# Finer waits for a split table on TensorE, and a separate index transfer for the first gathered block

### What does this kernel compute?

```python
e = jnp.stack([tbl_f[ids[:, f]] for f in range(40)], axis=1)   # (512, 40, 32)
iidx, jidx = jnp.triu_indices(40, k=1)                          # 780 pairs
z = einsum('bpd,pde,bpe->bp', e[:, iidx], bilinear_matrices, e[:, jidx])
h = concatenate([z, dense_ctx], axis=1)                         # (512, 796)
h = maximum(h @ W_top1 + b_top1, 0)                             # 512
h = maximum(h @ W_top2 + b_top2, 0)                             # 256
y = h @ W_top3
```

### Which lines change?

TensorE no longer waits once per table part for the last third of the split. It waits for the table transfer ahead of the matmuls with the upper halves, for the rest ahead of those with the rest, and for the last third ahead of those with it, at the first chunk of each part. The index tile keeps only the 24 gathered fields, laid out by block; the 16 columns of the first gathered block (block 3) come in one transfer, the other 80 in a second one that is issued after three more loads, and GpSimd waits for it ahead of its second block.

```diff
+LOOKED_UP = [k for k in range(NK) if k not in OH_BLOCKS]
+LOOKED_UP_FIELDS = [ORDER[FB * k + u] for k in LOOKED_UP for u in range(FB)]
+IDX_FIRST = FB * BT
...
-        idx = sb("idx", [P, BT * F], I32)
+        idx = sb("idx", [P, len(LOOKED_UP) * FB * BT], I32)
...
-            sp.dma_start(idx[:, :], ids).then_inc(ids_in, 16)
+            sp.dma_start(idx[:, 0:IDX_FIRST], ids[:, 0:IDX_FIRST]).then_inc(ids_in, 16)
             load_small_tables(0)
             load_small_tables(1)
             load_small_ids(1)
+            sp.dma_start(idx[:, IDX_FIRST:], ids[:, IDX_FIRST:]).then_inc(more_ids_in, 16)
             load_small_tables(2)
...
             for n, k in enumerate(looked_up):
+                if n == 1:
+                    pool.wait_ge(more_ids_in, 16)
...
-                        at = t * F + field
+                        at = (n * FB + u) * BT + t
...
-                    if (j, c) == (0, TBL_PARTS[1][0]):
-                        pe.wait_ge(tbl_last_made, 2)
                     if c == 0:
-                        pe.wait_ge(tbl_last_made, PART_OF_BLOCK[j] + 1 if j else 1)
                         blocks, units = SHARED_BANK_WAITS.get(("hot", k), (0, 0))
...
+                    n = next((n for n, (first, _) in enumerate(TBL_PARTS) if first == OH_FIRST[j] + c), None)
                     for part, values in enumerate(parts):
+                        if n is not None:
+                            ready, count = [(tbl_in[n], 16), (tbl_rest_made, n + 1), (tbl_last_made, n + 1)][part]
+                            pe.wait_ge(ready, count)
```

More of the change, by code:

```diff
@@ L384, in dlrm_tower @@
         L2_PARTS = [(0, slice(0, B), ps_h2[0]), (1, slice(0, B // 2), ps_h2[1]), (1, slice(B // 2, B), ps_late[0])]
-        ids_in = sem("ids_in")
+        ids_in, more_ids_in = sem("ids_in"), sem("more_ids_in")
         gathered = [sem(f"gathered{k}") for k in range(NK)]
@@ L479, in _ @@
             sp.wait_ge(y_out, 16)
-        looked_up = [k for k in range(NK) if k not in OH_BLOCKS]
+        looked_up = LOOKED_UP
         @block.gpsimd
@@ L839 @@
     arrays = {
-        "ids": np.ascontiguousarray(a["ids"].reshape(BT, P, F).transpose(1, 0, 2)).reshape(P, BT * F),
+        "ids": np.ascontiguousarray(a["ids"].reshape(BT, P, F)[:, :, LOOKED_UP_FIELDS].transpose(1, 2, 0)
+                                    ).reshape(P, len(LOOKED_UP_FIELDS) * BT),
         "ids_oh": low_halves(a["ids"].T[OH_FIELDS]).reshape(len(OH_BLOCKS), FB * B),
```

### What did one profiled run look like?

One profiled execution on the slowest core, in us unless ns is written; L12 is line 12 of the kernel. 1 busy time (PEld: TensorE's weight loads), 2 busy tenths in 40 slices (PEclk: granted clock), 3 DMA queues, 4 the chain that ended last, 5 costly groups with the idle time before them and its releaser, 6 DMA issues.

```text
span 176.2 us, 4867 instructions
## 1 busy us (share of the span) xinstructions
PE 166.4 (94%) x2134; PEld 54.8 (31%) x2134; DVE 144.0 (82%) x140; ACT 57.0 (32%) x61; POOL 116.1 (66%) x122
## 2 busy tenths in 40 slices
PE   6678998999989999999989999999999999999994
PEld 6334433333213222322322222222232223232362
DVE  1699999996489989999978999899988999890610
ACT  3699996990100111202211012112120121112511
POOL 2777777777777777777777777777799952222000
DMA  5999123420428940050000010000000000000000
GB/s 152 321 406 356 33 90 91 109 70 11 125 63 245 342 165 15 15 178 15 15 15 16 14 17 13 15 15 15 17 9 4 0 4 0 0 4 0 0 4 0
DMA packets 7789, 13.12 MB, mean 74 GB/s; under 512 B 2164, under 2 KB 4728, under 8 KB 7768
## 3 DMA queue, kind: packets, MB, share of 16 engines
q1 hardware_dynamic: 4552, 10.71, 17.4%
q0 software_dynamic: 3072, 1.58, 5.3%
q10 hardware_dynamic: 144, 0.52, 0.9%
HBM read 12.67 MB, written 0.00 MB: 72 GB/s over the span
## 4 chain that ended last, share of the span: by engine, by line
PE 47%; POOL 36%; issue 11%; DMA 3%; DVE 0%
POOL emb L500 36%; PE ps_z L717 15%; PE ps_t L703 14%; PE ps_x L751 9%; PE ps_t L763 4%; DMA idx<-ids 2%; PE ps_t L737 2%; PE ps_t L695 1%; DMA emb<-tbl,idx 1%; PE ps_t L730 1%; PE ps_x L676 1%; PE ps_z L774 1%; DVE prod L631 0%
## 5 line engine op out<-in xcount | busy, mean ns | idle before, releaser
L617 DVE TENSOR_TENSOR prod<-ps_t,xt 128x1024 f32<-128x1024 f32 x100 | 117.3, 1219 | 12.9 <-PE ps_t L703 7.5
L500 POOL DMA_INDIRECT emb<-tbl,idx x96 | 95.0, 990 | 31.8 <-issue 28.9
L703 PE MATMUL ps_t<-xt,w_sb 32*64 32x512 f32 x720 | 52.0, 612 | 1.3 <-ACT xt L538 0.8
L717 PE MATMUL ps_z<-prod,ones 128*32 128x512 f32 x400 | 51.8, 595 | 0.0
L523 ACT ACTIVATE hot_act<-ids,neg_ramp 128x2048 fp8e4<-128x2048 int16 x15 | 28.9, 1994 | 0.0
L751 PE MATMUL ps_x<-late_z,late_w 128*32 128x256 f32 x320 | 24.3, 389 | 0.0
L703 PEld LDWEIGHTS ps_t<-xt,w_sb 32*64 32x64 f32 x720 | 11.4, 129 | 37.8 <-DVE prod L617 32.3
L508 POOL TENSOR_TENSOR late_z<-late_z,tbl_oh 128x512 f32<-128x512 f32 x12 | 15.0, 1273 | 11.5 <-ACT tbl_oh L555 11.4
L555 ACT ACTIVATE tbl_oh<-ps_x 128x512 f32<-128x512 f32 x12 | 7.2, 598 | 43.0 <-PE ps_x L751 43.0
L577 DVE TENSOR_SCALAR hot_dve<-ids,ramp 128x2048 bf16<-128x2048 int16 x19 | 13.3, 745 | 4.2 <-DMA ids<-ids_oh 4.2
L717 PEld LDWEIGHTS ps_z<-prod,ones 128*32 128x32 f32 x400 | 11.7, 109 | 14.3 <-issue 5.9
(11 more groups left out here) (67 smaller groups left out, 93.3 us busy)
## 6 DMA issues: line engine op xcount, KB each, us to landing
ids<-ids_oh SPq DMA_DIRECT2D x3, 512.0 KB, 8.1
emb<-tbl,idx POOLq DMA_INDIRECT x96, 2.3
late_w<-w SPq DMA_DIRECT2D x1, 1280.0 KB
tbl_oh<-small_tables SPq DMA_DIRECT2D x2, 512.0 KB, 7.9
w_sb<-w_pairs SPq DMA_DIRECT2D x1, 704.0 KB, 4.2
tbl_oh<-small_tables SPq DMA_DIRECT2D x1, 640.0 KB
w_sb<-w_pairs SPq DMA_DIRECT2D x1, 640.0 KB
w_sb<-w_pairs SPq DMA_DIRECT2D x1, 576.0 KB, 4.7
```

The lines of the kernel that those rows point to most:

```text
L500: nc.gpsimd.indirect_dma_start(emb[:, n % E_RING, t, u * D:(u + 1) * D], None, tables[field], bass.IndirectOffsetOnAxis(ap=idx[:, at:at + ...
L617: nc.vector.tensor_tensor(prod[:, g % PROD_RING, :].rearrange("p (i b) -> p i b", i=2), ps_t[PAIR[g]][:, :].rearrange("p (i b) -> p i b", ...
L703: last = nc.tensor.matmul(o[cols, :], w_sb[s * D:(s + 1) * D, at:at + P // 2], xt[s * D:(s + 1) * D, kk, :], start=True, stop=True)
L717: last = nc.tensor.matmul(ps_z[q * D:(q + 1) * D, :], ones[:, v * D:(v + 1) * D], prod[:, t // 2 % PROD_RING, t % 2 * B:(t % 2 + 1) * B], ...
```

### How long did it take before?

| | before |
|---|---|
| time, median of 3 (us) | 178.45 (178.0 to 178.9) |
| profiled execution (us) | 178.07 |
| its span (us) | 176.2 |
| PE busy (us) | 166.4 (94%) |
| DVE busy (us) | 144.0 (82%) |
| POOL busy (us) | 116.1 (66%) |
| ACT busy (us) | 57.0 (32%) |

### What was predicted before the run?

It took the chain from the index transfer through GpSimd's gathers to block 7, where PE and then VectorE wait, as the limit to ease. Finer waits 0, gathers 0.45 us: 178.45 - 0.45 = 178.0 us, between 177.3 and 178.6 us.

### Did it help?

Run time went down by 0.77%.

| | before | after |
|---|---|---|
| time, median of 7 (us) | 178.46 (178.0 to 178.96) | 177.30 (177.06 to 177.44) |
| ratio after / before | | 0.9923 (0.9908 to 0.9938) |
| profiled execution (us) | 178.07 | 177.29 |
| its span (us) | 176.2 | 175.5 |

The kernel is 1.16 us faster by the medians. The two profiled executions lie 0.7 us of span apart: the one of before was among its fastest, 178.07 us where the median is 178.46.

The account below looks back on a forecast made before the run.

Parts of the forecast that it names:

- The step that failed: Gathers up to block 7: their earlier course was to gain 0.45 us, capped by PE's wait of 0.66 us.
- The finer waits: First block, PE's waits for table parts: gains at the second and third chunks are waited out at the fourth, 0 us.
- The reading that 1.02 us: First block: PE stood idle for table parts, at most 1.02 us of it ahead of the third one-hot chunk.
- The place of the gain: Block 7: PE waits 0.66 us for the last gather at 90.12 us, VectorE then idles 1.06 us.
- The gathers' earlier course: GpSimd's start: sooner by 1.45 us if the index transfer lands in 2.23 us; half of that estimated, 0.7 us.
- something lost beside VectorE: Gathers beside VectorE's early work: some of the estimated 0.7 us may be lost there; no size given.
- The cap of 0.66 us: Block 7: the gathers' gain is capped by PE's wait of 0.66 us for the last gather; 0.45 us counted.
- The slower case: First block: second index transfer delays the third table part past 11.78 us; 0.5 us passed on, 178.9 us; slower: 0.06.

### Why was the prediction wrong on the size?

The main cause: the transpose of block 7, some 90 us into the kernel, had waited for GpSimd's gathers, and the separate index transfer brings the last of them 1.29 us sooner. With that transfer split but the old waits the kernel took 177.63 us, with the finer waits alone 178.47 us, unchanged. With one gather left out of the kernel before it took 177.66 us, and with one added to the changed kernel 178.43 us, while the kernel before took 178.41 us in the same set of runs: most of the gain comes and goes with the place of the gathers. The step that failed is the size of that gain, counted at 0.45 us: it was 0.78 us between the two profiled executions and 1.16 us between the medians.

- *The finer waits were counted as 0 us.* That held as far as the runs can tell. PE starts the third one-hot chunk 0.91 us sooner and waits 0.69 us for ScalarE's one-hot at the fourth. Where no gather was late in the profile, the time with them was 177.20 us and without them 177.10 us. The reading that 1.02 us, ahead of the third chunk, was the most that PE stood for a table part was wrong: it stood 1.71 us ahead of the first. The 0.90 us won there are made up for at the fourth chunk as well.
- *The place of the gain, PE's wait ahead of block 7 and VectorE's gap behind it.* That held: the wait of 0.66 us is gone and the gap fell from 1.06 to 0.37 us.
- *The gathers' earlier course was put at 0.7 us from an earlier start, less something lost beside VectorE.* This term failed in both parts. The start moved by 0.40 us only: the 8 KB transfer let the first gather start at 4.30 us instead of 4.70, far from the 1.45 us that half was taken of, which supposed that a small index transfer lands as fast as a gather (2.23 us; it took 3.3). But the row of gathers then gained another 0.9 us where a loss was expected: from the first gather to the thirteenth it took 16.77 us instead of 17.71. They met VectorE's one-hots and table splits at other places; that this is why they were shorter is not shown. That the sum, 1.29 us, was more than enough to end PE's wait is in part luck.
- *The cap of 0.66 us, and 0.45 us counted under it.* This failed too. Nothing was lost of the 0.66 us of wait, and 0.10 us came on top, by which VectorE started sooner: 0.76 us, against 0.7 us of span and 0.78 us of time between the two profiled executions. And the cap was that of one execution, which took 178.07 us where the median of before was 178.46. The median moved by 1.16 us, more than twice the 0.45 forecast, to the lower edge of the range. That the wait is longer in the slower executions of before fits, but none of them was traced.
- *The slower case, the second index transfer delaying the third table part.* It did not come: VectorE split that part at 11.68 us, 11.78 before, with no wait.

What stays open is a rest of some 0.4 us: earlier gathers alone, with the one index transfer, gave 0.75 of the 1.16 us. The same gather left out of the changed kernel gave 177.20 us, and with the old waits 177.10 us, about 0.5 us less than with the one index transfer (177.66 us), though in none of the three profiles PE waited for a gather. So a lighter start, with the ids landing sooner, may be worth some tenths once the gathers are out of the way. The five profiles without a late gather speak for it in one way: their times, 177.22 to 177.75 us, rise with VectorE's first one-hot, from 5.57 to 6.18 us. But that one-hot began at 5.79 to 5.92 us in three profiles with one index transfer and at 5.19 to 6.18 us in five with two, which is too scattered to tell. The same scatter can be why the split transfer without the finer waits had runs up to 178.27 us around its profiled 177.30 us; late gathers in some of its executions can be it too, and none of those was traced. The finer waits are not the likely reason: the runs without a late gather show nothing for them.

### What carries over to other kernels?

A wait far into the kernel can hang on the first transfer: where an engine works through a row of operations without a pause, follow the row back to its start, and add up how long the operations take on the way, not only when the first begins. A wait whose end only brings the engine sooner to its next wait (here PE at ScalarE's one-hot, 0.69 us) is worth nothing however long it looks. A profiled execution should be placed among the measured times before its waits are taken as the cap of a gain: here it lay 0.39 us under the median.

### What did the runs show of the hardware?

With a tenth of the bytes the first index transfer landed 0.4 us sooner. From the list of transfers in the first 14 us of the changed kernel (KB, us from issue to landing):

```profile
idx<-ids SPq DMA_DIRECT2D x1, 8.0 KB, 3.3
```

The whole one, 80 KB, had taken 3.7 us.

Some gathers took longer beside VectorE's early work, by amounts that differed with where they met it. In the kernel before an indirect DMA occupied GpSimd for up to 1.56 us while VectorE made one-hots and split tables, and for 0.94 or 0.95 us every time from 41.6 us on, when VectorE only multiplied out of PSUM. In the three profiles where the first gather started 1.34 to 1.43 us ahead of VectorE's first one-hot, the first twelve took 16.77 to 16.81 us; at 0.74 to 1.09 us ahead (four profiles) they took 17.44 to 17.71 us, and at 2.03 us ahead 17.39 us. So 0.3 us of difference in that lead went with 0.9 us in the row. The Trainium skill, SBUF — State Buffer, SBUF: two separate sides, says that VectorE in its two-port modes keeps GpSimd out of the port pair they share, so that it can't write DMA descriptors meanwhile. The place of the slow gathers in this trace agrees in part: they are drawn out by 0.6 us at most (1.56 against 0.94 us), and some of those that overlap one-hots are not slowed (the gather at 5.71 us of the changed kernel took 0.94 us beside the one-hot at 5.69 us). No run here separated the cause.
